# Expert rows stored by tile and gathered by token block inside the expert stage

### What is the reference?

```python
def _L0_ffn_ref(hidden_states, router_w, e_bias, Wg, Wu, Wd, SWg, SWu, SWd):
    ...
    topk_idx, topk_w = _route(x, router_w, e_bias)          # 8 of 64 experts per token
    coef = jnp.zeros((T, E), topk_w.dtype).at[jnp.arange(T)[:, None], topk_idx].add(topk_w)
    g = jnp.einsum('th,ehi->tei', x, Wg)
    u = jnp.einsum('th,ehi->tei', x, Wu)
    h = jax.nn.silu(g) * u * coef[:, :, None]
    moe_out = jnp.einsum('tei,eih->th', h, Wd)
    shared = jax.nn.silu(x @ SWg) * (x @ SWu) @ SWd
    return (moe_out + shared).reshape(orig_shape)
...
x = x + _layernorm(_L0_attn_ref(_layernorm(x, axis=-1), ...), axis=-1)
x = x + _layernorm(_L0_ffn_ref(_layernorm(x, axis=-1), ...), axis=-1)
```

### What was edited?

The router's eight places of each token stay in SBUF for all chunks (`places`) instead of a row number in each scattered row, so rows have 257 columns, not 258. The expert stage stores each tile's weighted rows to their own place in a table `y_table` in DRAM. The 32 token blocks of 128 rows are finished inside the same stage: block b starts once tile 8b + 71 is stored, GpSimd gathers its eight rows per token in four pairs, VectorE sums them on top of the shared expert's rows, normalises and adds the residual, ScalarE makes the root, SyncE loads and stores. The last stage goes. The working buffers are carved from one SBUF tensor; the ring of loaded tiles has 6 slots (7 before), that of weighted rows 3 (6 before). The gate and up matmuls are two of 257 columns per tile, where there were two of 129 and two of 128. In the attention stage each chunk's shared and residual rows are stored in one transfer of 128 rows, not two of 64, and the zeroing of an accumulator goes.

```diff
-X_RING = 7
-Y_RING = 6
-ROW = 256 + 2
+BLOCKS = 32
+X_RING = 6
+Y_RING = 3
+ROW = 256 + 1
+TAIL = 5600
...
-def alloc_experts(nc, ctx, t):
-
-    t.x_slot = [t.xrow[0][:, :], t.xrow[1][:, :]] + [t.shared[:, ROW * i:ROW * i + ROW] for i in range(5)]
-    t.y_slot = [x[:, :] for x in (t.y, t.x_res, t.sh_y, t.sh_h, t.sh_sig)] + [t.xfs[:].rearrange("p k n -> p (k n)")]
-    t.xT_slot = [t.route[:, 256 * i:256 * i + 256] for i in range(3)]
-    t.h_slot = [t.squares[:, P * i:P * i + P] for i in range(3)]
-    t.hT_slot = [t.seen[:, P * i:P * i + P] for i in range(3)]
-    t.sig_slot = [x[:, i:i + P + 1] for x, i in ((t.shared, 5 * ROW), (t.route, 768), (t.groups, 0))]
-    t.to_row = [ctx.enter_context(nc.sbuf_tensor(f"to_row{i}", [P, 1], I32)) for i in range(8)]
-    t.share = [ctx.enter_context(nc.sbuf_tensor(f"share{i}", [P, 1], F32)) for i in range(8)]
-
-
-def alloc_finish(nc, ctx, t):
-
-    def ring(name):
-        return [ctx.enter_context(nc.sbuf_tensor(f"{name}{i}", [P, 4, 256], F32)) for i in range(4)]
-
-    t.sum0, t.sum1, t.row = ring("sum0_"), ring("sum1_"), ring("row")
-    t.eps = ctx.enter_context(nc.sbuf_tensor("eps", [P, 1], F32))
-    t.fin_stats = ctx.enter_context(nc.sbuf_tensor("fin_stats", [P, 4, 6], F32))
-    t.fin_mv = ctx.enter_context(nc.sbuf_tensor("fin_mv", [P, 2, 4, 2], F32))
-    t.fin_tmp = ctx.enter_context(nc.sbuf_tensor("fin_tmp", [P, 2, 2, 4], F32))
+def alloc_experts(t):
+
+    take = carve(t.tail, TAIL)
+    t.x_slot = [take(ROW) for i in range(X_RING)]
+    t.y_slot = [take(256) for i in range(Y_RING)]
+    t.xT_slot, t.h_slot, t.hT_slot, t.sig_slot = ([take(n) for i in range(3)] for n in (2 * P, P, P, P + 1))
+    t.term = [take(256) for i in range(4)]
+    t.x2_row = take(256)
+    take = carve(t.more, 544)
+    t.total_row = [take(256) for i in range(2)]
+    t.share, t.fin_stats, t.fin_mv, t.fin_tmp = take(8), take(6), take(2), take(2)
...
-def route_record(nc, t, link, row):
-
-    link(nc.vector.tensor_scalar(t.row_id[:], t.row_id[:], float(C), None, ALU.add))
-    nc.vector.tensor_copy(row[:, 256:257].bitcast(I32), t.row_id[:])
+def route_record(nc, t, link, n):
+
     link(nc.vector.max(t.place8[:], t.place[:]))
-    nc.vector.tensor_copy(t.place8_i[:], t.place8[:]).then_inc(t.sem["rec_ready"], 1)
-
-
-def scatter_row(nc, t, table, row, k):
+    nc.vector.tensor_copy(t.places[:, TOP * (n - 1):TOP * n], t.place8[:]).then_inc(t.sem["rec_ready"], 1)
...
-def experts(nc, t, d):
+def experts(nc, t, d, out):
 
     T_bank, gu_bank, hT_bank, y_bank = (0, 1), (2, 3, 4), 5, (6, 7)
+    last = TILES + 20
+
+    def closed(b):
+        return 8 * b + 71
+
+    def block_at(s, delay):
+
+        b, rest = divmod(s - delay - closed(0), 8)
+        return b if rest == 0 and 0 <= b < BLOCKS else None
+
     with nc.Block() as block:
         @block.sync
         def _(sp):
-            for i in range(TILES):
-                if i >= X_RING:
-                    sp.wait_ge(t.sem["h_ready"], i - X_RING + 1)
-                sp.dma_start(t.x_slot[i % X_RING][:, :], d.table[P * i + 1:P * i + P + 1, :]).then_inc(
-                    t.sem[f"row_loaded{i % X_RING}"], 16)
+            for s in range(last + 8):
+                if s < TILES:
+                    if s >= X_RING:
+                        sp.wait_ge(t.sem["h_ready"], s - X_RING + 1)
+                    sp.dma_start(t.x_slot[s % X_RING], d.table[P * s + 1:P * s + P + 1, :]).then_inc(
+                        t.sem[f"row_loaded{s % X_RING}"], 16)
+                i = s - 9
+                if 0 <= i < TILES:
+                    sp.wait_ge(t.sem["y_ready"], i + 1)
+                    sp.dma_start(d.y_table[P * i + 1:P * i + P + 1, :], t.y_slot[i % Y_RING]).then_inc(
+                        t.sem[f"y_stored{i % Y_RING}"], 16)
+                b = block_at(s, 24)
+                if b is not None:
+                    sp.wait_ge(t.sem["fin_done"], b + 1)
+                    for s2 in range(2):
+                        sp.dma_start(out[s2, C * b:C * b + C, :], t.total_row[b % 2][C * s2:C * s2 + C, :]).then_inc(
+                            t.sem[f"out_stored{b % 2}"], 16)
+                b = block_at(s, 10)
+                if b is not None:
+                    if b >= 2:
+                        sp.wait_ge(t.sem[f"out_stored{b % 2}"], 32 * (b // 2))
+                    sp.dma_start(t.total_row[b % 2], d.sh(b + 1)).then_inc(t.sem[f"sh_loaded{b % 2}"], 16)
+                b = block_at(s, 16)
+                if b is not None:
+                    need(sp, t, "fin_done", b)
+                    sp.dma_start(t.x2_row, d.x2(b + 1)).then_inc(t.sem["x2_loaded"], 16)
+            for j in range(2):
+                sp.wait_ge(t.sem[f"out_stored{j}"], 32 * (BLOCKS // 2))
 
         @block.gpsimd
         def _(pool):
-            for i in range(TILES):
-                pool.wait_ge(t.sem["y_ready"], i + 1)
-                if i >= 2:
-                    pool.wait_ge(t.sem[f"added{i % 2}"], 16 * (i // 2))
-                nc.gpsimd.indirect_dma_start(
-                    out=(d.acc0, d.acc1)[i % 2],
-                    out_offset=bass.IndirectOffsetOnAxis(ap=t.to_row[i % 8][:, 0:1], axis=0),
-                    in_=t.y_slot[i % Y_RING][:, :], in_offset=None, compute_op=ALU.add).then_inc(t.sem[f"added{i % 2}"], 16)
-            for j in range(2):
-                pool.wait_ge(t.sem[f"added{j}"], 16 * (TILES // 2))
+            for b in range(BLOCKS):
+                for j in range(Y_RING):
+                    pool.wait_ge(t.sem[f"y_stored{j}"], 16 * len(range(j, closed(b) + 1, Y_RING)))
+                for p in range(TOP // 2):
+                    m = TOP // 2 * b + p
+                    if m >= 2:
+                        pool.wait_ge(t.sem["pair_added"], m - 1)
+                    for k in range(2):
+                        at = TOP * b + 2 * p + k
+                        nc.gpsimd.indirect_dma_start(
+                            out=t.term[2 * (m % 2) + k], out_offset=None, in_=d.y_table[0:P * closed(b) + P + 1, :],
+                            in_offset=bass.IndirectOffsetOnAxis(ap=t.places[:, at:at + 1], axis=0)).then_inc(
+                                t.sem[f"gathered{m % 2}"], 16)
 
         @block.tensor
         def _(pe):
@@ -1473,10 +1492,9 @@
                 if i >= 3:
                     pe.wait_ge(t.sem["h_ready"], i - 2)
                 ps = t.ps[gu_bank[i % 3]]
-                for begin, n in ((0, P + 1), (P + 1, P)):
-                    for kt in range(2):
-                        mm = nc.tensor.matmul(ps[:, begin:begin + n], t.xT_slot[i % 3][:, P * kt:P * kt + P],
-                                              weights(i, 257 * kt + begin, n), start=(kt == 0), stop=(kt == 1))
+                for kt in range(2):
+                    mm = nc.tensor.matmul(ps[:, 0:257], t.xT_slot[i % 3][:, P * kt:P * kt + P],
+                                          weights(i, 257 * kt, 257), start=(kt == 0), stop=(kt == 1))
                 mm.then_inc(t.sem["gu_done"], 1)
 
             def turn(i):
@@ -1525,9 +1543,9 @@
                 if i >= 3:
                     act.wait_ge(t.sem["h_ready"], i - 2)
                 sig = t.sig_slot[i % 3]
-                link(nc.scalar.activation(sig[:], t.ps[gu_bank[i % 3]][:, 0:P + 1], ACT.Exp, scale=-1.0))
-                link(nc.scalar.activation(sig[:], sig[:], ACT.Ln, bias=1.0))
-                nc.scalar.activation(sig[:], sig[:], ACT.Exp, scale=-1.0).then_inc(t.sem["sig_ready"], 1)
+                link(nc.scalar.activation(sig, t.ps[gu_bank[i % 3]][:, 0:P + 1], ACT.Exp, scale=-1.0))
+                link(nc.scalar.activation(sig, sig, ACT.Ln, bias=1.0))
+                nc.scalar.activation(sig, sig, ACT.Exp, scale=-1.0).then_inc(t.sem["sig_ready"], 1)
 
             def copy_h(i):
                 act.wait_ge(t.sem["hT_done"], i + 1)
@@ -1535,24 +1553,37 @@
                     act.wait_ge(t.sem["y_done"], i - 2)
                 nc.scalar.copy(t.hT_slot[i % 3][:, :], t.ps[hT_bank][:, 0:P]).then_inc(t.sem["hT_ready"], 1)
 
-            for s in range(TILES + 4):
+            def root(b):
+                act.wait_ge(t.sem["fin_var"], b + 1)
+                link(nc.scalar.activation(t.fin_tmp[:, 0:1], t.fin_mv[:, 1:2], ACT.Ln, bias=t.tiny[:, 2:3]))
+                nc.scalar.activation(t.fin_tmp[:, 1:2], t.fin_tmp[:, 0:1], ACT.Exp, scale=-0.5).then_inc(
+                    t.sem["fin_guess"], 1)
+
+            for s in range(last + 2):
                 if s < TILES:
                     copy_x(s)
                 if 2 <= s <= TILES + 1:
                     sigmoid(s - 2)
-                if s >= 4:
+                if 4 <= s <= TILES + 3:
                     copy_h(s - 4)
+                b = block_at(s, 18)
+                if b is not None:
+                    root(b)
 
         @block.vector
         def _(dve):
+            links = [0]
+
+            def link(ins):
+                links[0] += 1
+                ins.then_inc(t.sem["fin_link"], 1)
```

(129 more changed lines are left out.)

120 lines of the change are left out of this document (27 added, 93 removed).

### What does the profiler show before the change?

How to read it: one execution, slowest core, us unless ns; L and a number is a source line. 1 busy time by engine, 2 the same in 40 slices (tenths; PEclk the granted TensorE clock), 3 DMA queues, 4 the chain that set the end, 5 groups by cost and what they waited for, 6 DMA issues and landing times. The chain is left out here.

```text
span 3448.8 us, 135741 instructions
## 1 busy us (share of the span) xinstructions
PE 2854.1 (83%) x56922; PEld 2530.5 (73%) x56922; DVE 2644.9 (77%) x6931; ACT 1951.0 (57%) x5132; POOL 1230.9 (36%) x1001
## 2 busy tenths in 40 slices
PE   4988888888888888888888888888735898889880
PEld 4887778878888877878888887778734676667770
DVE  3899988999989899999999889899942444444445
ACT  2656656656556665666556665666524555555650
POOL 3122322222223322222223222222223666666664
PEclk8999988899998898899999899899867999999995
DMA  3211111111111111111111111111157677767766
GB/s 114 88 55 41 35 44 39 35 38 46 35 35 41 35 38 44 35 38 46 35 35 41 35 38 44 35 41 41 34 204 204 110 115 114 113 111 115 115 110 210
DMA packets 193479, 240.15 MB, mean 70 GB/s; under 512 B 26737, under 2 KB 171250, under 8 KB 192114
## 3 DMA queue, kind: packets, MB, share of 16 engines
q1 hardware_dynamic: 132896, 151.22, 14.4%
q0 software_dynamic: 58368, 75.80, 13.7%
q10 hardware_dynamic: 1618, 4.46, 0.3%
HBM read 96.17 MB, written 135.20 MB: 67 GB/s over the span
## 5 line engine op out<-in xcount | busy, mean ns | idle before, releaser
L391 POOL DMA_INDIRECT table<-xrow,place_i x256 | 283.3, 1107 | 733.3 <-DVE BR L869 212.8
L1108 POOL COPY inv_r<-N 32x512 f32<-32x512 f32 x128 | 136.4, 1065 | 737.0 <-DVE N L844 733.0
L1478 PE MATMUL bank<-w,route 128*128 x2560 | 370.6, 288 | 34.7 <-issue 11.7
L1478 PEld LDWEIGHTS bank<-w,route 128*128 128x128 f32 x2560 | 311.7, 192 | 102.7 <-issue 99.3
L457 DVE TENSOR_TENSOR tri<-tri,step 128x58 f32<-128x58 f32 (+13 forms) x896 | 305.4, 341 | 30.7
L456 DVE TENSOR_TENSOR step<-tri 128x58 f32<-128x58 f32 (+13 forms) x896 | 301.4, 336 | 26.4
L1493 PE MATMUL bank<-w,seen 128*128 x640 | 213.8, 416 | 57.2 <-DVE y L1566 11.8
L1554 DVE COPY to_row<-shared 128x1 int32<-128x1 int32 x228 | 35.0, 154 | 276.3 <-DMA acc<-sh_h,to_row 48.4
L604 PE MATMUL bank<-xnT,wa 128*128 128x128 f32 x992 | 146.6, 318 | 56.0 <-ACT xnT L987 56.0
L604 PEld LDWEIGHTS bank<-xnT,wa 128*128 128x128 f32 x992 | 140.7, 230 | 60.3 <-ACT xnT L987 60.3
L1493 PEld LDWEIGHTS bank<-w,seen 128*128 128x128 f32 x640 | 95.8, 189 | 93.2 <-issue 88.2
(11 more groups left out here) (306 smaller groups left out, 8582.0 us busy)
## 6 DMA issues: line engine op xcount, KB each, us to landing
table<-blank SPq DMA_DIRECT2D x320, 129.0 KB, 2.8
shared<-table SPq DMA_DIRECT2D x228, 129.0 KB
w<-in_wpack_dram SPq DMA_DIRECT2D x16, 1540.0 KB, 19.5
xrow<-table SPq DMA_DIRECT2D x92, 129.0 KB
sum<-acc SPq DMA_DIRECT2D x16, 512.0 KB
acc<-blank SPq DMA_DIRECT2D x33, 128.0 KB, 3.0
x_rows<-y SPq DMA_DIRECT2D x64, 64.0 KB
x_res<-in_x_dram SPq DMA_DIRECT2D x64, 64.0 KB, 2.4
```

The costliest lines, as they stand in the source:

```text
L391: nc.gpsimd.indirect_dma_start(out=table, out_offset=bass.IndirectOffsetOnAxis(ap=t.place8_i[:, k:k + 1], axis=0), in_=row[:, :], in_offse ...
L1108: ins = nc.gpsimd.tensor_copy(t.inv[1][r, :, Q * (q % 2):Q * (q % 2) + Q], t.N[r, 16:32, :])
L1478: mm = nc.tensor.matmul(ps[:, begin:begin + n], t.xT_slot[i % 3][:, P * kt:P * kt + P], weights(i, 257 * kt + begin, n), start=(kt == 0), ...
```

### How fast was the old version?

| | |
|---|---|
| median of 3 runs | 3452.83 us (3444.62 to 3463.44) |
| the profiled execution | 3450.58 us, span 3448.8 us |
| busy share of the span | TensorE 83%, VectorE 77%, ScalarE 57%, GpSimd 36% |
| stretch 2900 to 3200 us (expert tiles) | TensorE busy 263.40 us, VectorE 140.71, ScalarE 178.24, GpSimd 199.34; DMA share 0.71, granted clock 1.00 |
| DMA queues, 2700 to 3300 us | GpSimd's indirect transfers 49.6% of 16 engines (33.31 MB), SyncE's loads 21.1% (33.70 MB) |

### What was predicted before the run?

It took the adding transfers, not TensorE, to bound the expert stage. From 3452 us it took 134 (tiles), 70 (last stage) and 3 (attention) and added 25 (last block): 3270 us, range 3215 to 3350.

### Did it help?

The edit saved 5.3% of the run time.

The kernel after takes 3267.89 us, the median of 4 runs (3265.07 to 3276.76); the kernel before takes 3453.22 us (4 runs). The ratio is 0.9467, 95% interval 0.9435 to 0.9498: faster by 185 us. The profiled execution took 3276.76 us, its span is 3274.9 us, 173.9 us under the span before.

A forecast was written before the change was run, and what follows sets the result against it.

The forecast's parts named there:

- What bounds the tiles before: Expert stage: adding transfers, not TensorE, bound the tiles at 2.35 us each; undisturbed tiles are 1.80 us apart on TensorE.
- The pace after: Expert stage: 1.93 us per tile, as VectorE, TensorE and ScalarE come near one another; 134 us less over 320 tiles.
- The cost of a sum: VectorE's block operations of 128x256: 0.31 us each, 0.45 us per tile with the links.
- The DMA engines' load: Expert stage: loads, store, gather and block transfers bring the DMA engines to about 1.6 us per tile.
- The route to a slower kernel: Gathers occupy DMA engines like adding transfers, up to 2.7 us per tile; then about 3516 us; chance of slower 0.03.
- The end: Behind the last tile: the last stage's 70 us go, about 25 us for the last block come back.
- Attention: Attention stage: one small VectorE operation less per chunk, about 3 us saved.

The follow-up runs named there:

- the first experiments: Follow-up kernels run beside the kernel before, such as it with plain stores in place of its adding transfers: 3279.18 us beside 3460.82 us.

### Why the prediction came out right, and which of its steps missed

The main cause of the measured 185 us is the end of the adding transfers' waits for one another. In the kernel before, each tile ended in an indirect transfer that added into one of two accumulators in DRAM, and each waited until the one two tiles back had landed; two such transfers started 4.6 to 5.0 us apart, so the 320 tiles ran at 2.36 us each while TensorE needed 1.80 us. Replacing them alone by plain stores, with everything else as before, brought the tiles to 1.83 us and the kernel from 3460.8 to 3279.2 us; keeping them but with four accumulators instead of two brought 1.86 us per tile and 3298.0 us. Both kernels do less than the whole job: the first never sums the routed rows, the second's last stage reads only two of its four accumulators.

Point by point:

- **What bounds the tiles before.** The prediction said the adding transfers and not TensorE, and read it from VectorE's idle time ahead of its first operation of a tile. That held. It left open whether their order or their load on the DMA engines was at fault: with four accumulators the same transfers ran with a DMA share of 0.86 instead of 0.71, and neither TensorE nor VectorE waited for a transfer, so it was the order. The length of the transfer has a part in it: plain stores that still waited for the one two tiles back landed in 2.0 to 2.2 us instead of 3.8 to 3.9 us and held up nothing.
- **The pace after.** 1.93 us per tile was forecast from three engines near one another; 1.80 us before the first block, 2.03 us from then on, and 1.96 us over all (627.6 us / 320) were measured. The size was near and the reason was the wrong one. VectorE was taken to need 1.7 us and ScalarE 1.6 us per tile; they were busy 1.59 and 1.39 us. VectorE is not a limit: with its block sums cut to 8 of 256 columns the tiles stayed at 2.01 us. The extra 0.23 us is mostly the gathers' bytes: without the gathers a tile took 1.86 us, with gathers of a quarter of the width 1.89 us. In the trace it shows as TensorE waiting for late loads, 8.5 us ahead of their transposes in 300 us with the gathers and 1.6 us without. These waits come about once per block: SyncE issues in one order, and a block's two output stores and its load of the residual rows go ahead of the next tile's load, which in one case went out 3.56 us behind the one before and took 3.75 us to land (median without gathers 2.4 us). Whether another queue for the block's transfers, or seven slots for loaded tiles as before instead of six, would end the waits was not tried.
- **The cost of a sum.** 0.31 us for a 128x256 sum was estimated as a quarter of one four times larger (1.24 us); it takes 0.42 us (418 and 425 ns for the two). A sum has a part that doesn't shrink with its width: cut to 8 columns it still took 0.16 us. The Trainium skill, "VectorE: DVE Perf Modes", section "The TRN2 errata — SBUF-src ops pay a fixed extra latency per instruction", gives (N + 151) / 0.96 ns for such a sum of N float32 columns, from which I estimate 424 ns at 256 and 1224 ns at 1024 columns; this case's traces agree at both widths, 0.42 and 1.24 us. The step moved nothing, as VectorE had time.
- **The DMA engines' load.** About 1.6 us per tile was forecast; the share of 0.78 of 2.03 us is 1.58 us. The load was foreseen, but the pace was not made to depend on it, and there it did. The route to a slower kernel needed gathers as costly as adding transfers (1.17 us of all engines per tile); they took 0.55 us. Its sum was also too high: load and store at 0.50 us each, an eighth of a block's three transfers at the same price (0.19 us) and 1.17 us are 2.36 us per tile, not 2.7. That is the old pace, and with the last stage gone it would have given about 3404 us, not a slower kernel.
- **The end.** The removed stage was put at 70 us and the part that comes back behind the last tile at 25 us. The two traces show 76.7 us before and 24.3 us after from the last weighting to the end. The 70 us were counted to 3442 us, where the last row shown of that stage's chain begins, and the span ends at 3448.8 us.
- **Attention.** 3 us were forecast. The two traces differ by 4.4 us, but over all profiled executions the first tile is weighted at 2627 to 2637 us in the three kernels with the old attention code and at 2605 to 2623 us in the five with the new one, and on one chip at 2636 and 2637 against 2609 and 2615 us. So this term was probably sized too small: the medians differ by 185 us, of which the two other parts of the profiled executions explain 117 and 52, and 16 us are left for it. That is an estimate from single traces; seven executions of the kernel before, beside the first experiments, lay up to 22 us apart. Which of its edits does it (two small operations on VectorE per chunk, 0.15 us each, fewer and larger stores, no zeroing) was not tried and stays open.

The total came out 2 us from the forecast (3270 against 3268 us), and that closeness is luck, because these misses cancel: the tiles gave 117 us rather than 134, the end 52 rather than 45, and the rest lies ahead of the first tile.

The other parts of the change carry little. The wide matmuls look to be worth 9 us in the tiles (636.3 us with the narrow ones, 627.6 with the wide ones, one trace each), not to be told in the whole time. Finishing the blocks among the tiles trades about evenly against a stage at the end: the plain-store kernel spent 581.2 us on the tiles and 64.7 us behind them, 646 us; the kernel after spends 627.6 and 24.3, 652 us. But the plain-store kernel leaves the summing of the routed rows out, and the kernel after does it in that time.

### What carries over to other kernels?

Where every transfer must wait for an earlier one into the same memory, count the chains and the time from start to start before looking at any engine's busy share: two chains of 4.7 us held a pipeline that needed 1.80 us, and doubling the chains freed it as well as removing them did, up to the 1.86 us from one issue on GpSimd to the next (1.56 us each and 0.30 us between two). When the chains are gone the next limit is shared and soft: here the gathers cost 0.17 us per tile at a mean DMA share of 0.78 by making loads late, so fewer bytes helped and a lighter VectorE didn't. Look also at what stands ahead of a late load in the program of the engine that issues it. Where small terms (9 us for the matmuls) drown in the spread of a long stage elsewhere, compare the stage in the traces, not the whole time.

### What was not expected of the hardware?

- An adding transfer of 128 rows took 1.56 us of GpSimd's time to issue and 1.17 us of all 16 DMA engines (49.6% of 600 us over 255 tiles), a gather of the same 128 KB 0.98 us and 0.55 us.
- The DMA engines held a share of 0.86 with adding transfers and loads, with no wait for them seen on VectorE or TensorE; at 0.78 with gathers, loads and stores loads were late. The mean share alone does not tell when loads come late; here they did where a block's transfers were issued ahead of them.
- TensorE ran 99% busy at a granted clock of 1.00 (2.4 GHz) in the tiles, while over the first 2500 us, which are mostly attention, it was 86% busy at a granted clock of 0.90 on average.
